# Two-layer graph network on one core: node stages that move two groups per transfer, load rows ahead, and begin the angle chain one turn earlier

## The chip, the cores and the metric

The kernel runs on one core of one Trainium2 chip. Its five engines are TensorE (PE, with its weight loads PEld), VectorE (DVE), ScalarE (ACT), GpSimd (POOL) and SyncE (SP), which here only issues transfers. The metric is the device time of one execution in microseconds. The median of three runs of the kernel before is 2985.8 us (2984.57 to 2990.55).

## The reference

There are 100,000 nodes of 160 features (64 scalars and 32 vectors of three components), padded to 100,352 rows, and 25,000 edges, padded to 25,088. Two layers follow each other.

```python
# layer 0
tp  = products of a two-layer perceptron of the edge with the gathered node row x[dst]
agg = segment_sum(tp, src, N) / 32
out_s = agg_s @ W_out_s + s @ W_skip0        # silu of 64, sigmoid gates of 32
out_v = agg_v @ W_out_v + v @ W_skip1        # gated by them
x = layernorm(x + concat(silu, gate * out_v))
# layer 1 (node_attr is one number per node)
agg = segment_sum(edge_feat(x[src]), dst, N) / sqrt(10)
angle = 0.1 * (agg_s @ W3) * node_attr / sqrt(96)
x = layernorm(x + cos(angle) * (x @ W_sc) + sin(angle) * (agg @ W2))
```

The output matrices of both layers are applied to the edge messages, ahead of the sum, so the node stage reads a row of 192 (layer 0) or 161 (layer 1) sums per node, in which column 0 of layer 1 is the raw angle.

## The kernel before, in words

Four stages run one after the other, and each engine has its own instruction stream with semaphores between them. An edge stage works on 98 pairs of 128-edge tiles. It gathers node rows, multiplies, and adds the messages to a table in HBM (`sums0`, `sums1`) by indirect DMAs that GpSimd issues (line 468). Each pair's scatter waits until the pair before has landed, and VectorE's line 904 waits for a landing too. In layer 0's edge stage SyncE also writes zeros into `sums1`, one transfer of 693 KB per pair (line 342).

A node stage works on 196 groups of 512 nodes: 128 partitions of J = 4 rows. A group needs its x rows (322 KB, line 391) and its sums (384 KB in layer 0, 322 KB in layer 1, line 395), and its result (322 or 320 KB) is stored by line 401. The x rows live in a ring of 16 slots (`node_x`). The sums live in a ring of 8 slots in layer 0 and 16 in layer 1 (`node_sums`). The same tile, read as `zeros`, is the source of the zero transfers. One semaphore per slot, `node_loaded`, counts both loads. SyncE issues the loads of a group 8 (layer 0) or 14 (layer 1) turns ahead, and the store three turns behind, in one order: loads of group s+lead, then store of group s-3. Each wait of that queue holds whatever is behind it. Every engine runs its node stage as a loop whose body is 16 turns written out (`run_turns`); the first 16 and the last 20 turns or so stand outside.

Work on a group in layer 0: TensorE transposes x (lines 710, 711: eight products), ScalarE copies the result out (826), TensorE adds the sums and multiplies by the skip weights (723, 725, 726), VectorE forms the scalars (1004), ScalarE gates (816, 819), VectorE applies gates (990), GpSimd adds x (496), VectorE takes the statistics (967, 977), GpSimd raises to the power -1/2 (481), ScalarE normalises (841).

In layer 1, VectorE multiplies the product by cos(angle) and adds x (1039), GpSimd multiplies the sums by sin(angle) (583), VectorE adds the two (1050). The angles are worked out by GpSimd for a batch of eight groups at once, in eight stages (lines 524 to 543) that are spread over turns 4 to 7 of the batch before. Stage 0 first waits for the loads of all eight groups. ScalarE takes the sines (833, 834) in turn 7, and GpSimd forms `by_sin` and `by_cos` (551 to 560) in turn 7 too, behind stage 7 and the power of line 481; line 1039 of the next batch waits for `by_cos`. Ahead of each node stage TensorE waits for the last scatters and runs four wide warming products (736).

## Time and profile before

| | us |
|---|---|
| median of three runs | 2985.8 |
| the profiled execution, whole | 2979.3 |
| its span, first to last instruction | 2977.5 |
| PE busy / PEld busy | 2391.6 / 2140.2 |
| DVE / ACT / POOL busy | 2054.8 / 1777.8 / 2097.9 |

The edge stage of layer 0 ends at about 975 us of the span, the node stage of layer 0 at about 1670 us, the edge stage of layer 1 at about 2334 us, and the node stage of layer 1 with the span. A busy share is an average over stages with different limits, so the stages have to be read one by one. "Idle before, releaser" names what ended the time in which an engine did nothing; "issue" stands for nothing that the trace shows.

### The profile page before, as it was taken

To read this page: it belongs to the slowest core of one execution; us is meant where nothing else is said; L and a number is where in the kernel's file an instruction comes from. 1 tells how busy PE (TensorE), PEld (TensorE's weight loads), DVE (VectorE), ACT (ScalarE), POOL (GpSimd) and SP (SyncE) were. 2 spreads that over 40 slices of the span, in tenths; PEclk is the share of its full clock that TensorE was granted. 3 is DMA by queue.
4 is the path that set the end of the run, shared out by engine and by line. 5 is a ranking of instruction groups with operands and counts; after the bars stand their busy time and mean duration, and the time that the engine had idled before them with its cause. 6 is when DMAs were issued, how large, how long until landed. Compare 5 with 4: busy or idle time off the path is not lost.

```text
span 2977.5 us, 70460 instructions
## 1 busy us (share of the span) xinstructions
PE 2391.6 (80%) x17068; PEld 2140.2 (72%) x17068; DVE 2054.8 (69%) x9619; ACT 1777.8 (60%) x4185; POOL 2097.9 (70%) x2128
## 2 busy tenths in 40 slices
PE   0038888888887899999999678788877699999997
PEld 0026676667666899999999566666666588888886
DVE  0025666666666588787777566666666499999998
ACT  0013333333333699899888544444444399999998
POOL 5026666666666577676676588787887489888888
PEclk9999999999999999999999799999999899999999
DMA  9976777777776899999988355555555799999995
GB/s 388 430 284 146 168 163 163 160 166 164 162 163 133 298 302 318 300 303 306 309 291 301 86 75 73 73 73 74 72 75 72 220 318 317 316 316 315 316 316 181
DMA packets 386844, 647.86 MB, mean 218 GB/s; under 512 B 124352, under 2 KB 213808, under 8 KB 382640
## 3 DMA queue, kind: packets, MB, share of 16 engines
q1 hardware_dynamic: 311472, 579.01, 58.8%
q0 software_dynamic: 75264, 67.79, 17.0%
q14 instruction: 87, 0.71, 0.1%
q8 instruction: 21, 0.34, 0.0%
HBM read 338.68 MB, written 307.92 MB: 217 GB/s over the span
## 4 chain that ended last, share of the span: by engine, by line
PE 25%; issue 21%; DMA 18%; DVE 11%; POOL 10%; ACT 6%; SPq 5%; another core or an unknown queue 2%; POOLq 1%; DVEq 0%; ACTq 0%
DMA sums<-acc,sidx 14%; PE wide L726 5%; PE wide L725 5%; PE wide L723 4%; SPq L342 4%; POOL sums L468 3%; PE wide L710 2%; PE wide L711 2%; DMA gidx<-in_dst_cols 2%; ACT node_y L841 2%; DVE wide L1039 2%; PE wide L639 2%; POOL got L453 2%; DVE node_stats L967 2%
## 5 line engine op out<-in xcount | busy, mean ns | idle before, releaser
L468 POOL DMA_INDIRECT sums<-acc,sidx x392 | 634.7, 1619 | 275.1 <-issue 100.1
L725 PE MATMUL wide<-w_skip_s,node_xT 128*128 128x96 f32 (+1 forms) x3136 | 585.3, 268 | 60.4 <-DVE node_y L1050 60.4
L726 PE MATMUL wide<-w_skip_v,node_xT 128*128 128x96 f32 x3136 | 630.2, 283 | 0.0
L725 PEld LDWEIGHTS wide<-w_skip_s,node_xT 128*128 128x128 f32 x3136 | 496.9, 192 | 100.2 <-issue 100.0
L481 POOL TENSOR_TENSOR node_rstd<-node_varp,minus_half 128x4 f32<-128x4 f32 x392 | 398.7, 1017 | 218.2 <-DVE node_varp L1024 167.1
L726 PEld LDWEIGHTS wide<-w_skip_v,node_xT 128*128 128x128 f32 x3136 | 478.9, 193 | 0.0
L639 PE MATMUL wide<-w_fc_in_s,hsT 128*128 128x288 f32 (+1 forms) x784 | 275.2, 434 | 250.2 <-DVE prod L947 122.9
L763 ACT ACTIVATE xs<-wide 128x448 f32<-128x448 f32 (+1 forms) x196 | 96.3, 491 | 594.9 <-PE wide L640 594.9
L826 ACT ACTIVATE node_xT<-wide 128x1024 f32<-128x1024 f32 x392 | 393.6, 1004 | 36.3 <-PE wide L711 36.3
L967 DVE BATCH_NORM_STATS2 node_stats<-node_y 128x6 f32<-128x160 f32 x1568 | 391.1, 312 | 0.1
L710 PE MATMUL wide<-ident,node_x 128*128 128x128 f32 x1568 | 365.2, 273 | 1.2 <-DMA node_sums<-sums 1.1
L711 PE MATMUL wide<-ident,node_x 128*128 128x128 f32 x1568 | 365.1, 273 | 0.0
L841 ACT ACTIVATE node_x<-node_y,node_shift,node_rstd 128x160 f32<-128x160 f32 x784 | 342.5, 511 | 13.0 <-DVE node_shift L1015 12.7
L841 ACT ACTIVATE node_y<-node_y,node_shift,node_rstd 128x160 f32<-128x160 f32 x784 | 342.1, 508 | 12.6 <-POOL node_shift L589 10.7
L453 POOL DMA_INDIRECT got<-in_x_rows,gidx x196 | 199.4, 1017 | 211.2 <-DMA gidx<-in_dst_cols 150.8
L639 PEld LDWEIGHTS wide<-w_fc_in_s,hsT 128*128 128x128 f32 x784 | 125.7, 196 | 292.7 <-DVE prod L934 116.9
L904 DVE TENSOR_TENSOR sidx<-move,key 128x2 int32<-128x2 f32 x196 | 31.5, 160 | 421.9 <-DMA sums<-acc,sidx 421.8
L496 POOL TENSOR_TENSOR node_y<-node_y,node_x 128x640 f32<-128x640 f32 x196 | 281.4, 1436 | 48.0 <-DVE node_y L990 31.9
L670 PE MATMUL wide<-hid,w_fc 64*64 64x256 f32 (+1 forms) x392 | 128.6, 408 | 208.3 <-DMA got<-in_x_rows,gidx 189.5
L1039 DVE SCALAR_TENSOR_TENSOR wide<-wide,by_cos,node_x 128x160 f32<-128x160 f32 x784 | 243.2, 380 | 43.5 <-POOL by_cos L560 41.2
L453 POOL DMA_INDIRECT got<-x_rows,gidx x196 | 197.0, 1005 | 78.5 <-issue 67.7
L583 POOL TENSOR_TENSOR node_sums<-node_sums,by_sin 128x640 f32<-128x640 f32 x196 | 246.1, 1256 | 5.2
(116 smaller groups left out, 5695.6 us busy)
## 6 DMA issues: line engine op xcount, KB each, us to landing
sums<-node_sums SPq DMA_DIRECT2D x32, 2376.0 KB, 54.6
node_sums<-sums SPq DMA_DIRECT2D x196, 384.0 KB, 5.3
sums<-node_sums SPq DMA_DIRECT2D x92, 693.0 KB, 4.0
node_x<-in_x_rows SPq DMA_DIRECT2D x196, 322.0 KB, 4.2
x_rows<-node_x SPq DMA_DIRECT2D x196, 322.0 KB, 4.0
node_x<-x_rows SPq DMA_DIRECT2D x196, 322.0 KB, 3.7
node_sums<-sums SPq DMA_DIRECT2D x196, 322.0 KB, 4.8
out_rows<-node_y SPq DMA_DIRECT2D x196, 320.0 KB, 3.5
```

What stands on the lines that cost most here:

```text
L453: nc.gpsimd.indirect_dma_start(L.got[b][:, a, S:S + ROW], None, L.rows, bass.IndirectOffsetOnAxis(ap=L.gidx[b][:, a:a + 1], axis=0)).then_ ...
L468: nc.gpsimd.indirect_dma_start(L.sums, bass.IndirectOffsetOnAxis(ap=L.sidx[b][:, a:a + 1], axis=0), L.acc[b][:, a, :], None, bounds_check= ...
L481: nc.gpsimd.tensor_tensor(node_rstd[b][:, :], node_varp[b][:, :], minus_half[:, 0:J], ALU.pow).then_inc(L.rstd_ready, 1)
L639: mm(pWX[:, a, 0:end], L.hsT[:, e], fc2_in_s[:, :], start=True, stop=True)
L710: nc.tensor.transpose(xt[:, j * P:(j + 1) * P], x[:, j, 0:P], ident[:, :])
L711: last = nc.tensor.transpose(xt[:, (J + j) * P:(J + j + 1) * P], x[:, j, D - P:D], ident[:, :])
L725: mm(o[:, j, 0:so], xT[:, j * P:(j + 1) * P], ws[:, 0:so], start=L.k == 1, stop=L.k == 1)
L726: last = mm(o[:, j, so:so + V3], xT[:, (J + j) * P:(J + j + 1) * P], wv[:, :], start=L.k == 1, stop=L.k == 1 or j % 2 == 1)
L826: f(node_xT[b][:, :], xt_psum[b][:, 0:XT], ACT.Copy).then_inc(L.xt_ready, 1)
L841: last = f(res[:, j, :], y[:, j, :], ACT.Identity, bias=node_shift[b][:, j:j + 1], scale=node_rstd[b][:, j:j + 1])
L967: last = nc.vector.bn_stats(node_stats[:, j, :], node_y[t.slot(Y_RING)][:, j, :])
L1039: last = v.scalar_tensor_tensor(o[:, j, :], o[:, j, :], by_cos[h.slot(2)][:, t.offset % BATCH, j:j + 1], L.x[b16][:, j, 0:D], ALU.mult, AL ...
```

## The change

A transfer now moves two groups. Rows are dealt out so that a partition holds eight consecutive rows, four of each group of the pair, and a transfer has 128 descriptors of twice the length. The x ring has eight slots of two groups, the sums ring four (layer 0) or eight (layer 1). `node_loaded` is split into `x_loaded` and `sums_loaded`. SyncE runs 98 turns; it issues the loads of pair u+4 (layer 0) or u+7 (layer 1) and the store of pair u-2. The x rows of the first 4 or 7 pairs are issued before SyncE waits for the last scatters (`load_x_ahead`). TensorE's transposes wait for x alone; in layer 0 its line 723 gets a wait of its own for the sums. In layer 1 the eight angle stages are issued in turns 3, 4 and 5 in place of 4 to 7, the sines in turn 6, and the first two factor stages of turn 7 stand ahead of the power of line 481, the third behind it.

```diff
-        node_loaded, node_stored = ring("node_loaded", RING), ring("node_stored", RING)
+        x_loaded, sums_loaded, node_stored = ring("x_loaded", TWOS), ring("sums_loaded", TWOS), ring("node_stored", TWOS)
...
+        TWOS, AHEAD = RING // 2, (4, 7)
...
+        def load_x(sp, L, two):
+            b = two.slot(TWOS)
+            sp.dma_start(L.x_two[b], two_groups(L.x_dram, two)).then_inc(L.x_loaded[b], 16)
...
             def turn(s):
+                u = s.plus(ahead)
+                if u.exists:
+                    if u.back(ahead):
+                        if u.back(TWOS):
+                            if L.k == 0:
+                                sp.wait_ge(L.stored[u.slot(TWOS)], 16 * u.plus(-TWOS).round + 16)
+                            else:
+                                sp.wait_ge(L.y_ready, 2 * (u.n - TWOS) + 2)
+                        load_x(sp, L, u)
+                    if L.k == 0 and u.back(slots):
+                        sp.wait_ge(L.t_ready, 2 * (u.n - slots) + 2)
+                        sp.wait_ge(L.o_done, 2 * (u.n - slots) + 2)
+                    sp.dma_start(L.agg_two[u.slot(slots)], two_groups(L.sums, u)).then_inc(L.sums_loaded[u.slot(TWOS)], 16)
+                u = s.plus(-2)
+                if u.exists:
+                    sp.wait_ge(L.norm_ready, 2 * u.n + 2)
+                    sp.dma_start(two_groups(L.out_dram, u), res_two[u.slot(len(res_two))]).then_inc(L.stored[u.slot(TWOS)], 16)
...
+            load_x_ahead(sp, nodes[0])
             for b in range(2):
                 sp.wait_ge(layers[0].scattered[b], 32 * (PAIRS // 2))
...
             sync_edges(sp, layers[1])
+            load_x_ahead(sp, nodes[1])
...
             def turn(s):
-                angle_stages(s, {4: (0,), 5: (3,), 6: (5,), 7: (7,)})
+                angle_stages(s, {3: (0,), 4: (3,), 5: (6,)})
+                factor_stages(s, (0, 1))
                 t = s.plus(-2)
                 if t.exists:
                     pool_rstd(pool, L, t)
-                angle_stages(s, {4: (1,), 5: (4,), 6: (6,)})
+                angle_stages(s, {3: (1,), 4: (4,), 5: (7,)})
+                factor_stages(s, (2,))
...
-                angle_stages(s, {4: (2,)})
+                angle_stages(s, {3: (2,), 4: (5,)})
...
+                    if L.k == 0:
+                        wait_apart(pe, of(L.sums_loaded, t), served(L, t))
...
-                t = s.plus(1)
+                t = s.plus(2)
                 if L.k == 1 and t.offset % BATCH == 0 and t.exists:
```

## Rows read from the trace of the kernel before

**Rows 1.** Engines by stretch: busy PE, PEld, DVE, ACT, POOL, PEclk, DMA share, GB/s.

```profile
1000.00:1640.00 640.00, 615.13 (x5181) 610.95 (x5180) 510.20 (x2776) 582.31 (x1295) 449.15 (x370) 0.99 0.91 304
2400.00:2900.00 500.00, 459.16 (x3841) 425.83 (x3840) 492.93 (x2082) 477.04 (x1161) 449.28 (x761) 1.00 0.95 317
```

**Rows 2.** Timeline, VectorE, layer-0 nodes: start us, length us, operation [idle before].

```profile
1255.78 0.56 DVE L1004 TENSOR_TENSOR node_t<-wide,node_sums 128x384 f32<-128x384 f32 x1 [0.53 <-PE wide L726]
1259.06 0.56 DVE L1004 TENSOR_TENSOR node_t<-wide,node_sums 128x384 f32<-128x384 f32 x1 [0.53 <-PE wide L726]
1263.58 0.55 DVE L990 SCALAR_TENSOR_TENSOR node_y<-node_gate,wide 128x384 f32<-128x384 f32 x1 [3.13 <-ACT node_x L841]
```

**Rows 3.** Waits of VectorE, layer-0 nodes: total us, times, longest us.

```profile
DVE node_mv L977 <- issue: 18.6, 10, 3.1
DVE node_y L990 <- ACT node_x L841: 19.3, 6, 3.4
DVE node_y L990 <- issue: 16.6, 4, 4.8
```

**Rows 4.** Timeline, VectorE, another loop return; then engines in that stretch.

```profile
1207.96 0.56 DVE L990 SCALAR_TENSOR_TENSOR node_y<-node_gate,wide 128x384 f32<-128x384 f32 x1 [4.85 <-issue]
1212.18 0.38 DVE L977 BATCH_NORM_AGGREGATE node_mv<-node_stats 128x2 f32<-128x6 f32 x4 [2.29 <-issue]
...
1208.00:1212.00 4.00, 3.34 (x28) 3.31 (x28) 1.89 (x6) 1.53 (x3) 1.43 (x1) 1.00 0.63 187
```

**Rows 5.** DMA view: instruction queue (packets, MB, share); one load (KB, landing us).

```profile
q14 instruction: 61, 0.50, 0.3%
...
node_sums<-sums SPq DMA_DIRECT2D x196, 322.0 KB, 4.8
```

**Rows 6.** Line 1039: its waits in all (us, times); then timeline.

```profile
  POOL by_cos L560: 41.2, 24
...
2556.81 1.27 DVE L1039 SCALAR_TENSOR_TENSOR wide<-wide,by_cos,node_x 128x160 f32<-128x160 f32 x4 [0.36 <-POOL by_cos L560]
```

**Rows 7.** Timeline, GpSimd, layer-1 nodes: stage 0; turn 7 of a batch.

```profile
2543.97 0.30 POOL L524 TENSOR_TENSOR angle_raw<-node_sums,node_x 128x32 f32<-128x32 f32 x1
2554.61 1.03 POOL L481 TENSOR_TENSOR node_rstd<-node_varp,minus_half 128x4 f32<-128x4 f32 x1
2556.51 0.27 POOL L560 TENSOR_TENSOR by_cos<-angle_cosine,node_x 128x32 f32<-128x32 f32 x1
```

**Rows 8.** Timeline, SyncE's queue, end of edges and start of nodes, layer 1; GpSimd.

```profile
2312.24 0.33 SPq L374 DMA_DIRECT2D geom<-in_edge_y  x1
2333.97 0.33 SPq L391 DMA_DIRECT2D node_x<-x_rows  x1
...
2350.47 0.29 POOL L524 TENSOR_TENSOR angle_raw<-node_sums,node_x 128x32 f32<-128x32 f32 x1 [18.41 <-DMA node_sums<-sums]
```

**Rows 9.** Timeline, VectorE, the same start; engines during five us of loading.

```profile
2355.53 1.27 DVE L1039 SCALAR_TENSOR_TENSOR wide<-wide,by_cos,node_x 128x160 f32<-128x160 f32 x4 [32.94 <-POOL by_cos L560]
...
2340.00:2345.00 5.00, 4.90 (x43) 4.50 (x42) 0.00 (x0) 2.05 (x2) 0.00 (x0) 1.00 1.04 405
```

**Rows 10.** Timeline, last pairs of layer-0 edges: VectorE, SyncE's queue, VectorE.

```profile
946.77 0.16 DVE L904 TENSOR_TENSOR sidx<-move,key 128x2 int32<-128x2 f32 x1 [1.61 <-DMA sums<-acc,sidx]
...
950.58 2.77 SPq L342 DMA_DIRECT2D sums<-node_sums  x2
...
955.89 0.16 DVE L904 TENSOR_TENSOR sidx<-move,key 128x2 int32<-128x2 f32 x1 [3.90 <-DMA sums<-acc,sidx]
```

**Rows 11.** Timeline, VectorE, last pair but one of layer-1 edges.

```profile
2321.63 0.16 DVE L904 TENSOR_TENSOR sidx<-move,key 128x2 int32<-128x2 f32 x1 [1.81 <-DMA sums<-acc,sidx]
```

**Rows 12.** Timeline, TensorE, start of layer-0 nodes; the page's group of it.

```profile
982.65 0.33 PE L710 MATMUL wide<-ident,node_x 128*128 128x128 f32 x1 [1.12 <-DMA node_sums<-sums]
...
L710 PE MATMUL wide<-ident,node_x 128*128 128x128 f32 x1568 | 365.2, 273 | 1.2 <-DMA node_sums<-sums 1.1
```

**Rows 13.** Chain that ended last, end of layer-0 nodes: start us, length.

```profile
1668.01 2.28 DMA x_rows<-node_x
```

More of the change, by code:

```diff
@@ L291, in build_gnn, with of @@
         by_sin = [sb("by_sin%d" % b, [P, BATCH, J]) for b in range(2)]
[L293 removed]
+        x_loaded, sums_loaded, node_stored = ring("x_loaded", TWOS), ring("sums_loaded", TWOS), ring("node_stored", TWOS)
         def served(L, t):
[L297 to L298 removed]
+            two = t.over(2)
+            earlier_layer = len(range(two.slot(TWOS), GROUPS // 2, TWOS)) if L.k == 1 else 0
+            return 16 * (two.round + 1 + earlier_layer)
+        def of(sems, t):
+            return sems[t.over(2).slot(TWOS)]
         def node_layer(k):
@@ L328, in build_gnn, with two_groups @@
         nodes = [node_layer(0), node_layer(1)]
-        def group(dram, turn, w):
-            return dram[0:NODES, :].rearrange("(g p j) w -> g p (j w)", p=P, j=J)[turn.n]
+        def two_groups(dram, turn):
+            return dram[0:NODES, :].rearrange("(g p j) w -> g p (j w)", p=P, j=2 * J)[turn.n]
         block = ctx.enter_context(nc.Block())
@@ L403, in sync_nodes @@
-            run_turns(sp, GROUPS, RING, lead, 3, turn)
-        def wait_stored(engine, L):
-            for b in range(RING):
-                engine.wait_ge(L.stored[b], 16 * (L.k + 1) * len(range(b, GROUPS, RING)))
+                u = s.plus(ahead)
[11 more added lines that the diff above has]
+                    sp.dma_start(L.agg_two[u.slot(slots)], two_groups(L.sums, u)).then_inc(L.sums_loaded[u.slot(TWOS)], 16)
@@ new lines, in turn, with load_x_ahead @@
+                u = s.plus(-2)
+                if u.exists:
+                    sp.wait_ge(L.norm_ready, 2 * u.n + 2)
+                    sp.dma_start(two_groups(L.out_dram, u), res_two[u.slot(len(res_two))]).then_inc(L.stored[u.slot(TWOS)], 16)
+            run_turns(sp, GROUPS // 2, TWOS, ahead, 2, turn)
+        def wait_stored(engine, L):
+            for b in range(TWOS):
+                engine.wait_ge(L.stored[b], 16 * (L.k + 1) * len(range(b, GROUPS // 2, TWOS)))
+        def load_x_ahead(sp, L):
+            for n in range(AHEAD[L.k]):
+                load_x(sp, L, Turn(0, n, TWOS, GROUPS // 2))
@@ L564, in angle_stages, with factor_stages @@
                 t = s.plus(BATCH - s.offset % BATCH)
-                if t.exists and s.offset % BATCH >= BATCH // 2:
+                if t.exists:
                     for stage in stages.get(s.offset % BATCH, ()):
                         angles(t, t.over(BATCH), stage)
+            def factor_stages(s, stages):
+                t = s.plus(1)
+                if t.exists and t.offset % BATCH == 0:
+                    for stage in stages:
+                        factors(t, t.over(BATCH), stage)
             def turn(s):
-                angle_stages(s, {4: (0,), 5: (3,), 6: (5,), 7: (7,)})
+                angle_stages(s, {3: (0,), 4: (3,), 5: (6,)})
+                factor_stages(s, (0, 1))
                 t = s.plus(-2)
@@ L577, in turn @@
                     a, h = t.slot(RING), t.over(BATCH)
-                    if t.offset % BATCH == 0:
-                        for stage in range(3):
-                            factors(t, h, stage)
                     fs = by_sin[h.slot(2)][:, t.offset % BATCH, 0:J].unsqueeze(2).to_broadcast((P, J, D))
```

44 lines of the change are left out of this document (14 added, 30 removed).

## Prediction, made before the result was known

> **What bounds the kernel now.** I read the stretches first, then the timeline of the engine that is full in each, then its waits, then the seams between stages. The page's overall shares mix four stages and say little.
>
> In layer-0 nodes (first row) TensorE is busy 615.13 of 640 us and VectorE 510.20; in layer-1 nodes VectorE is busy 492.93 of 500 us and TensorE 459.16 [rows 1]. The DMA engines are 91% and 95% busy in the two, but neither full engine waits for a load there. The reader is to see that a cheaper transfer is worth nothing by itself in a node stage: it would have to end a wait of TensorE in the one and of VectorE in the other.
>
> The layer-0 period is 3.28 us a group (1255.78 to 1259.06), so a loop of 16 would take 52.5 us. At each return of the loop VectorE stands still for some 3 to 5 us before its first instruction, and again a few instructions on [rows 2, 4]. There are ten such returns, with 19.3 + 16.6 us before line 990 and 18.6 us before line 977 [rows 3]. In that stretch the queue of kind "instruction" moves 61 packets of 8 KB, beside a data queue that keeps the DMA engines full [rows 5]. I read the stall as VectorE fetching its loop body again. It is the only large loss inside layer-0 nodes, and a transfer can touch it only by lengthening or shortening the fetch.
>
> In layer-1 nodes VectorE's one regular wait is line 1039 for `by_cos`: 41.2 us in 24 waits, of which the first is 32.94 us, at the start of the stage [rows 6, 9]. The other 23 are 8.3 us, 0.36 us each.
>
> **The change part by part.** The sum is made against the profiled execution: 2979.3 us with a span of 2977.5. The median shown is 2985.8, 6.5 us more; I carry the difference over to the median.
>
> Angle chain (turns 3 to 5, sines in turn 6, two factor stages ahead of line 481). The same instructions run, none is added. Before, in turn 7 the power of line 481 starts at 2554.61 and `by_cos` starts at 2556.51 and takes 0.27, and VectorE, ready at 2556.45, starts at 2556.81 [rows 6, 7]. After it, stage 7 (0.2 us) is gone from turn 7 and two stages of 0.25 us each from turn 6, of which about half reaches turn 7 as an earlier start; the order inside the turn does not change what stands before `by_cos` (square, by_sin, cosine, one power). Its end moves from 2556.78 to some 2556.33, just ahead of VectorE. What gets later is the power of turn 7 by some 0.4 us, then line 841 of that group; the next group's turn takes it up. ScalarE's sines move one turn forward into a turn where stage 7 ended over a microsecond before. Value: -8.3 us. Bounds: -8.3 and 0, as the margin is only 0.1 us.
>
> Start of layer-1 nodes. Stage 0 needs eight groups. Before, sixteen transfers of 322 KB (5.28 MB) are issued from 2333.97 on, and stage 0 starts at 2350.47, 16.5 us after the first [rows 8]. The DMA engines ran at 405 GB/s [rows 9], so 13.0 us is data and 3.5 us the rest. After, only the sums are left to load, four transfers of 644 KB, 2.64 MB: 6.5 + 3.5 = 10.0 us. From stage 0 on the chain to line 1039 at 2355.53 is serial and the same. TensorE's first products were done long before, so nothing else is late. Value -6.5 us; bounds -8.3 (half of 16.5) and -4.
>
> The x loads ahead are not free: in layer 1 seven transfers of 644 KB, 4.6 MB, are issued behind the last edge load (2312.24) [rows 8] and take 11.4 us at 405 GB/s, while scatters are in flight. Their landings are on the path, since line 904 waits for each [rows 11]. The nearest row is layer 0's own zero transfers: with two of 693 KB issued at 950.58 the landing kept VectorE 3.90 us in place of 1.61 [rows 10], 2.3 us for 1.39 MB, 1.15 us a transfer. Two landings fall into the 11.4 us (the one seen at 2321.63 and the one a pair, 6.2 us, before it), each at most as much delayed as that one: +4.6 us. Bounds 0 and 7.5 (all 4.6 MB at that rate).
>
> In layer 0 four x transfers (2.6 MB, 6.5 us) come right behind those two zero transfers. They lengthen a delay that is there by one transfer's worth: +1.2 us; bounds 0 and 4.3. In return the second group's transposes no longer wait 1.12 us for the shared semaphore [rows 12]: -1.1 us, as TensorE sets the pace from there on.
>
> Ends of the stages. The last store carries two groups, issued when the second is done: at the end of layer 0 the landing took 2.28 us for one [rows 13]; 322 KB more at 405 GB/s is 0.8 us, in both layers: +1.6 us; bounds 0 and 3.
>
> Steady node stages, transfers. Cost 0. In layer 0 the sums of a pair are issued when its older pair is read, seven groups or 23 us before use. In layer 1 a group takes 3.1 us (2082 instructions of VectorE, 13 a group, are 160 groups in 500 us [rows 1]). Stage 0 moves from 2543.97 [rows 7] to some 3.1 us before, and the last pair it needs is released by line 1050 three groups ahead of it: 9 us, against a landing of 4.8 us for 322 KB [rows 5] and perhaps 7 for the double. This cover of 2 us is the thinnest; the rival below prices its end. The extra wait and no-operation on TensorE in layer 0 stand behind eight transposes of 0.11 us each, and line 710, which already has such a pair in front, shows 1.2 us of idle in 1568 [rows 12]: 0. Behind it on TensorE stand lines 723 to 726 and then VectorE's line 1004, so if it were seen it would cost in each of 196 groups.
>
> Fetches of VectorE's loop. The change leaves its instruction count as it is, but each data descriptor in front of a fetch is twice as long. The stall before line 990 is 3.6 us on average (35.9 over 10) [rows 3]; the one of 2.29 us before line 977 at 1212.18 fell into a stretch where the DMA engines were 63% busy [rows 4], which I take for a fetch nearly without company. So 1.3 us of each is contention. It doubles at worst (+13 us over ten returns) and goes at best (-13 us). No row decides; I take 0, since the bytes per microsecond stay.
>
> Sum: -8.3 - 6.5 + 4.6 + 1.2 - 1.1 + 1.6 + 0 = -8.5 us. 2979.3 becomes 2970.8, and the median 2977.3.
>
> The Trainium skill, page "DMA: Bandwidth & Descriptors", section "Queues, rings and completion order", says that a DMA engine changes between queues only at the end of a whole packet of several descriptors. If that governs, doubling a descriptor doubles what a fetch waits for, which is the next rival's case; the 1.15 us that a zero transfer adds to a scatter agrees in kind.
>
> **The rivals.**
>
> Longer fetches (slower). A returning VectorE asks for its loop body while eight descriptors of 5 to 6 KB stand before it on each DMA engine in place of eight of 2.5 to 3 KB. For it: the stall is longer (4.85) where the data queue is full and shorter (2.29) where it is not [rows 4]. Against it: two of the ten waits apart, most are close to 3.1 us with the queue just as full [rows 2]. Price: +1.3 us on both stalls of each return, 26 us at the most, 13 in the middle; it decides from 0.9 us a return, where the sum reaches zero. Time: 2977.3 + 13 = 2990.
>
> The gains are used up (no change). Landings are delayed by the full 7.5 and 4.3 us, +6 over the sum: 2983. Or the sums of the double transfer land after more than 9 us, twice the 4.8 of rows 5: stage 0 at turn 3 then holds GpSimd some 0.6 us past its slack, VectorE's wait for `by_cos` comes back, and 8.3 us are lost again: 2986. For it: the DMA engines are 95% busy. Against it: only three transfers are then in flight.
>
> Shorter fetches (faster). Fewer, longer descriptors leave the DMA engines less busy at the same bytes, and the 1.3 us goes: 2964. For it there is only that loads alone ran at 405 GB/s while the mixed traffic reaches 304 and 317.
>
> **How the numbers follow.** A difference under 0.2% (6 us) is what the measurement can't tell from none. Forecast case (2973 to 2982) 0.45; gains used up 0.22; longer fetches 0.2; shorter fetches 0.13. The forecast case is faster by over 6 us four times in five, and the shorter fetches always; the used-up case is nearly all within 6 us; the longer fetches are slower by over 6 us for some 0.15 and within it for the rest. That gives faster 0.50, same 0.30, slower 0.20. The range runs from the shorter fetches at 2964 to just past the longer at 2993; the likeliest case's own is 2973 to 2982.
>
> **What would show each step.** Right: line 1039 with one wait for `by_cos`, of about 26 us; stage 0 about 10 us after the last scatter; line 904 at 3 to 4 us in the last two pairs of layer-1 edges; the waits of lines 990 and 977 at loop returns near 36 and 19 us in total. Wrong: 23 waits for `by_cos` still there; stall totals over 60 us (longer fetches) or near 40 (shorter); TensorE idle before line 723 in steady turns of layer 0; GpSimd idle before line 524.

## The result, and the profile after

The changed kernel takes 2991.5 us (median of 20 executions, 2983.4 to 2996.7) against 2985.1 for the kernel before (20 executions, 2974.1 to 2991.6). The ratio is 1.002, 95% interval 1.0011 to 1.0030: slower by some 6 us. The forecast was 2977, faster by 8.5. The profiled execution is 2991.2 us with a span of 2989.5, 12.0 more than the span before.

I took the span apart at marks of VectorE that both kernels have: in each layer the fourth-last and the last scatter index (line 904 before, 932 after) and the first node operation (1004 and 1032; 1039 and 1067), and the last node operation of line 1004 or 1032 in layer 0. A seam is the stretch in which one stage ends and the next begins.

| stretch | before us | after us | difference | predicted |
|---|---|---|---|---|
| to the fourth-last scatter index, layer 0 | 940.3 | 946.0 | +5.7 | 0 |
| the last three scatter intervals, layer 0 | 22.0 | 25.7 | +3.7 | +1.2 |
| last scatter index to first node operation, layer 0 | 24.0 | 23.0 | -0.9 | -1.1 |
| layer-0 nodes, first to last operation of that line | 672.4 | 686.7 | +14.3 | 0 |
| on to the fourth-last scatter index, layer 1 | 644.1 | 644.0 | -0.1 | +0.8 |
| the last three scatter intervals, layer 1 | 18.9 | 27.5 | +8.6 | +4.6 |
| last scatter index to first node operation, layer 1 | 33.9 | 26.3 | -7.6 | -6.5 |
| layer-1 nodes, to the end | 622.0 | 610.2 | -11.8 | -8.3 and +0.8 |

The first line is no effect of the change. Over all profiled kernels of this study that mark lies between 939.2 and 954.6, with no order by what was changed. It is why a difference of single spans says little here, and why stages are compared below.

**Layer-0 nodes.** First the engines by stretch, in the columns of [rows 1]:

```profile
1000.00:1640.00 640.00, 608.69 (x5058) 606.31 (x5058) 496.72 (x2702) 568.52 (x1258) 437.76 (x361) 0.98 0.90 296
2400.00:2900.00 500.00, 467.85 (x3916) 433.87 (x3914) 500.00 (x2120) 483.08 (x1183) 457.38 (x774) 1.00 0.90 323
...
1160.00:1162.00 2.00, 1.44 (x14) 1.20 (x12) 0.00 (x0) 1.16 (x3) 0.00 (x0) 1.00 0.99 412
1162.00:1164.00 2.00, 0.00 (x0) 0.00 (x0) 0.00 (x0) 0.00 (x0) 0.00 (x0) 1.00 0.27 112
1164.00:1166.00 2.00, 1.09 (x8) 1.09 (x9) 1.70 (x6) 0.00 (x0) 1.00 (x1) 0.95 0.02 4
1166.00:1168.00 2.00, 2.00 (x10) 2.00 (x10) 1.71 (x12) 1.73 (x4) 0.83 (x2) 0.50 0.34 50
1168.00:1170.00 2.00, 2.00 (x15) 2.00 (x15) 1.68 (x11) 1.71 (x6) 2.00 (x2) 0.69 0.87 218
1170.00:1172.00 2.00, 2.00 (x18) 2.00 (x18) 1.89 (x10) 2.00 (x6) 1.42 (x3) 1.00 1.01 343
```

Beside the first two rows of before, TensorE has lost busy time in layer 0 (615.13 to 608.69) and VectorE too, and in layer 1 VectorE is now full, 500.00 of 500. The two-microsecond windows are one loop return. From 1162 to 1164 nothing runs on any engine. From 1166 to 1168 TensorE gets through 10 matrix products, at a granted clock of 0.50, the lower of its two levels (1.2 of 2.4 GHz); in the last row, back at 1.00, through 18.

The same return on VectorE's timeline (start, length, operation, idle before):

```profile
1158.54 0.16 DVE L1052 TENSOR_SCALAR node_varp<-node_mv 128x4 f32<-128x4 f32 x1
1164.30 0.55 DVE L1018 SCALAR_TENSOR_TENSOR node_y<-node_gate,wide 128x384 f32<-128x384 f32 x1 [5.60 <-issue]
...
1166.53 0.38 DVE L1005 BATCH_NORM_AGGREGATE node_mv<-node_stats 128x2 f32<-128x6 f32 x4 [0.29 <-issue]
```

The waits of VectorE in 1000 to 1640 (total, times, longest):

```profile
DVE node_y L1018 <- issue: 52.6, 10, 5.8
DVE node_mv L1005 <- issue: 4.1, 10, 0.7
```

The DMA view of the same stretch, the instruction queue and two of the loads:

```profile
q14 instruction: 58, 0.48, 0.3%
...
node_sums<-sums SPq DMA_DIRECT2D x90, 768.0 KB, 5.7
node_x<-in_x_rows SPq DMA_DIRECT2D x90, 644.0 KB, 7.8
```

Set these beside [rows 3]. VectorE's stalls at returns add up to 57 us after and 54.5 before, nearly the same, yet the stage is 14.3 us longer. What changed is their shape: two stalls a return (3.6 and 1.9 us on average) have become one of 5.3 with 0.4 behind it. The instruction queue carries as many packets of 8 KB as before (58, and 61 in [rows 5]). The start of each of these packets is in the trace. Before, the first one starts 1.3 us into the stall (0.9 to 1.6) and the second 2.8 to 5.8 us behind it; after, the first starts 3.2 us in (2.7 to 3.8) and the second 2.4 to 2.5 us behind it, in nine of the ten returns of each kernel. VectorE goes on 2.0 to 2.2 us after the start of the first packet in 18 of the 20 returns. So the wait ahead of the first packet grew by 1.9 us, and the second packet now comes in time but for 0.4 us, which accounts for two stalls becoming one.

TensorE, the engine that sets the pace here, can hide a part of each stall. Its waits for VectorE in that stretch, after:

```profile
PE wide L751 <- DVE node_y L1018: 31.3, 10, 3.7
```

And in the kernel before:

```profile
PE wide L723 <- DVE node_y L990: 24.9, 19, 2.8
```

So 24.9 us of the stalls reached TensorE before and 31.3 after: 6.4 us more. The rest is its clock. I summed, over the 320 windows of 2 us from 1000 to 1640, the share of the full clock that wasn't granted: 3.4 us before (two of the ten returns), 13.6 us after (eight of them), 10.2 us more. 6.4 + 10.2 = 16.6 against the 14.3 measured; the two terms are not independent, and 2.3 us of them are not accounted for.

**The seams.** VectorE's timeline: the last two scatter indices of each layer, which wait for the landing of an earlier scatter (they answer [rows 10, 11]), and the first node operation of layer 1:

```profile
962.54 0.16 DVE L932 TENSOR_TENSOR sidx<-move,key 128x2 int32<-128x2 f32 x1 [4.80 <-DMA sums<-acc,sidx]
971.70 0.16 DVE L932 TENSOR_TENSOR sidx<-move,key 128x2 int32<-128x2 f32 x1 [3.93 <-DMA sums<-acc,sidx]
...
2342.64 0.16 DVE L932 TENSOR_TENSOR sidx<-move,key 128x2 int32<-128x2 f32 x1 [6.19 <-DMA sums<-acc,sidx]
2353.00 0.16 DVE L932 TENSOR_TENSOR sidx<-move,key 128x2 int32<-128x2 f32 x1 [5.99 <-DMA sums<-acc,sidx]
...
2379.32 1.27 DVE L1067 SCALAR_TENSOR_TENSOR wide<-wide,by_cos,node_x 128x160 f32<-128x160 f32 x4 [25.36 <-POOL by_cos L580]
```

The x loads that SyncE's queue issues ahead of them in layer 1:

```profile
2335.36 5.54 SPq L390 DMA_DIRECT2D node_x<-x_rows  x7
```

GpSimd's stage 0, which answers [rows 8]:

```profile
2374.27 0.29 POOL L544 TENSOR_TENSOR angle_raw<-node_sums,node_x 128x32 f32<-128x32 f32 x1 [10.95 <-DMA node_sums<-sums]
```

In layer 1 each of the two landings behind the seven x loads costs VectorE 6.0 to 6.2 us in place of 1.81 [rows 11], 4.2 and 4.4 us more. GpSimd's wait for the sums is 10.95 us in place of 18.41 [rows 8]; the first node operation waits 25.36 us in place of 32.94 [rows 9].

**Layer-1 nodes.** The page's group of that line (busy us, mean ns, idle before it):

```profile
L1067 DVE SCALAR_TENSOR_TENSOR wide<-wide,by_cos,node_x 128x160 f32<-128x160 f32 x784 | 247.1, 403 | 26.1 <-POOL by_cos L580 25.4
```

One wait for `by_cos` is left of the 24 in [rows 6], the first of the stage. The period is 3.07 us a group at every group, 49.1 us for 16, where before every eighth group took 3.5 us and 16 took 50.0.

### The profile page after: what moved, and what is told of

Read it like the earlier page. It is cut to its first block, busy times and chain, and to the rows that moved or that the text cites. A ratio compares the mean times of both kernels' runs of the same rounds, so it can differ in the third digit from the quotient of the medians.

```text
span 2989.5 us, 68868 instructions
## 1 busy us (share of the span) xinstructions
PE 2405.5 (80%) x17068; PEld 2155.5 (72%) x17068; DVE 2052.7 (69%) x9619; ACT 1777.4 (59%) x4185; POOL 2096.2 (70%) x2128
## 4 chain that ended last, share of the span: by engine, by line
PE 27%; DVE 20%; issue 18%; DMA 18%; POOL 6%; SPq 5%; ACT 3%; another core or an unknown queue 2%; POOLq 1%; DVEq 1%; ACTq 0%
DMA sums<-acc,sidx 15%; DVE wide L1067 7%; PE wide L754 5%; PE wide L753 5%; DVE node_stats L995 5%; PE wide L751 4%; POOL sums L487 4%; SPq L350 4%; DVE node_mv L1005 3%; PE wide L736 2%; PE wide L737 2%; PE wide L665 2%; POOL got L472 2%; DMA gidx<-in_dst_cols 2%
## 5 line engine op out<-in xcount | busy, mean ns | idle before, releaser
L854 ACT ACTIVATE node_xT<-wide 128x1024 f32<-128x1024 f32 x392 | 393.3, 1004 | 36.7 <-PE wide L737 36.4
L472 POOL DMA_INDIRECT got<-in_x_rows,gidx x196 | 199.6, 1018 | 210.4 <-DMA gidx<-in_dst_cols 151.7
L472 POOL DMA_INDIRECT got<-x_rows,gidx x196 | 196.7, 1004 | 79.1 <-issue 67.6
## 6 DMA issues: line engine op xcount, KB each, us to landing
node_x<-in_x_rows SPq DMA_DIRECT2D x98, 644.0 KB, 7.8
x_rows<-node_x SPq DMA_DIRECT2D x98, 644.0 KB, 6.8
node_x<-x_rows SPq DMA_DIRECT2D x98, 644.0 KB, 4.5
node_sums<-sums SPq DMA_DIRECT2D x98, 644.0 KB, 5.6
```

Source lines behind the costliest of these rows:

```text
L472: nc.gpsimd.indirect_dma_start(L.got[b][:, a, S:S + ROW], None, L.rows, bass.IndirectOffsetOnAxis(ap=L.gidx[b][:, a:a + 1], axis=0)).then_ ...
L854: f(node_xT[b][:, :], xt_psum[b][:, 0:XT], ACT.Copy).then_inc(L.xt_ready, 1)
```

## The experiments

Eighteen kernels ran. The ratios are to the kernel before on the same chip. The theory at the outset (A) was that the return of VectorE's layer-0 loop is dearer because of the two-group transfers; the rivals were the length of a descriptor, the bytes in front of the fetch, and the x loads ahead.

### Short descriptors, same transfers

```
-            L.x_two = [node_x[:, 2 * b:2 * b + 2, :, :].rearrange("p b j w -> p (b j w)") for b in range(TWOS)]
+            L.x_two = [node_x[:, 2 * b:2 * b + 2, :, :].rearrange("p b j w -> p b (j w)") for b in range(TWOS)]
...
-            return dram[0:NODES, :].rearrange("(g p j) w -> g p (j w)", p=P, j=2 * J)[turn.n]
+            return dram[0:NODES, :].rearrange("(g b p j) w -> g p b (j w)", b=2, p=P, j=J)[turn.n]
```

The sums and the stores likewise.

> The changed kernel with the rows dealt out as before: a transfer still moves two groups, but with 256 descriptors of half the length. Theory A (a fetch of VectorE's loop waits for the descriptors in front of it, so their length counts): the ten waits before the first instruction of VectorE's loop body in layer-0 nodes fall from 5.2 us back to about 3.6 each, and the kernel is some 12 to 17 us faster than the changed one, 8 to 10 us under the kernel before. Theory B (the number of bytes in front of the fetch counts, whatever their cut): the waits stay at 5.2 us and the time is that of the changed kernel, 6 us over the kernel before.

2997.1 us, ratio 1.0019 (1.0002 to 1.0036), as the changed kernel. Line 1018 waits 53.6 us in ten times, at most 5.8, as with long descriptors, and layer-0 nodes take 689.4 us. Halving every descriptor made nothing better. In the prediction I had weighed a rule of the Trainium skill, page "DMA: Bandwidth & Descriptors", section "Queues, rings and completion order": an engine changes queues only at the end of a whole packet. This run speaks against descriptor length as its handle here; how descriptors are grouped into packets it does not show.

### One-group transfers inside the changed kernel

```
- sp.dma_start(L.x_two[b], two_groups(L.x_dram, two)).then_inc(L.x_loaded[b], 16)
+ for h in range(2):
+     sp.dma_start(L.x_two[b][:, h, :], two_groups(L.x_dram, two)[:, h, :]).then_inc(L.x_loaded[b], 16)
```

The sums and stores likewise, waits counting 32.

> The changed kernel with every two-group transfer issued as two one-group transfers back to back (half the descriptors and half the bytes each; order of the queue, rings and row layout otherwise as changed). Theory A and B both: waits at loop returns back to about 3.6 us if the size of a transfer or descriptor is the cause. Theory C (the burst is the cause: two groups' loads issued together, at whatever size): the waits stay at 5.2 us. Expected by A: 8 to 10 us under the kernel before.

2985.9 us, ratio 0.9982 (0.9967 to 0.9997). Layer-0 nodes take 673.7 us, against 686.7 with two-group transfers and 672.4 before. VectorE's wait rows of it:

```profile
DVE node_y L1021 <- issue: 46.1, 10, 5.1
DVE node_mv L1008 <- issue: 3.6, 10, 0.6
```

And TensorE's:

```profile
PE wide L754 <- DVE node_y L1021: 24.8, 10, 3.0
```

A return is stalled 0.65 us less, TensorE's idle is back at 24.8 us, and the clock that was not granted falls from 13.6 to 6.8 us. So some 13 of the 14.3 us in layer-0 nodes belong to two groups in one transfer, and with the run before it: to the bytes of a transfer, not the length of its descriptors. Each figure is one profile; with the layer-0 loop in this place, the four kernels with two-group transfers lie at 684.6 to 689.4 us and the three with one-group transfers at 672.4 to 677.6, so the size is good to some 5 us and its sign is plain.

The packets of the instruction queue say what is behind it. The first starts, on average over ten returns, 1.3 us into the stall in the kernel before, 2.5 us here, 3.2 us in the changed kernel and 3.3 us with short descriptors. The same bytes issued as two transfers back to back delay it by 1.2 us, and as one transfer by 0.7 us more. The stalls stay in one piece here too, so what joined them is not the size of a transfer but, as far as these starts show, that the loads are issued in pairs; that was not tried by itself.

### The angle chain alone

```
- angle_stages(s, {4: (0,), 5: (3,), 6: (5,), 7: (7,)})
+ angle_stages(s, {3: (0,), 4: (3,), 5: (6,)})
+ factor_stages(s, (0, 1))
```

And its other calls, in the kernel before.

> The kernel before with only the angle chain moved (turns 3 to 5, sines in turn 6, two factor stages ahead of the power). If the gain of layer-1 nodes comes from the chain alone, the 23 waits for by_cos vanish and with them 0.47 us in each of 24 batches: 11 us under the kernel before. If the double transfers had a part in it: less, and waits of GpSimd for loads in turn 3.

2981.6 us, ratio 0.9975 (0.9958 to 0.9993), -7.5 us. Layer-1 nodes take 613.2 us in place of 622.0 and have no wait for `by_cos` after the first. But GpSimd now has a wait that was not there, for the one-group sums:

```profile
POOL angle_raw L524 <- DMA node_sums<-sums: 14.1, 17, 1.5
```

It lengthens the rounds of 16 groups, which take 49.1 to 50.0 us here and 2.5 us more in ten rounds than at the flat 49.1 of the changed kernel. That one has no such wait in that stretch. I had looked for the wait with the double transfer; it came with the loads of the kernel before. The size of a transfer is not what avoids it: the kernel with one-group transfers issued in pairs has no such wait either, and 49.1 us in every round. So pairing the loads is worth some 2.5 us once the chain begins early; which part of the pairing does it is not shown.

Layer-0 nodes take 677.6 us in this run, with VectorE's program and the transfers of layer 0 as in the kernel before (672.4): single profiles of this stage differ by that much.

### VectorE's layer-0 loop halved

```
-            run_turns(dve, GROUPS, RING, 4, 3, turn)
+            run_turns(dve, GROUPS, Y_RING, 4, 3, turn)
```

In layer 0 of the changed kernel, with VectorE's wait for the sums left out there (TensorE's products carry it).

> The changed kernel with VectorE's loop of layer-0 nodes written out over 8 turns in place of 16 (its wait for the sums, which TensorE has waited for already, is dropped, so that no slot of 16 is named). Theory: the stalls are fetches of a loop body that is longer than what VectorE holds; at half the length they vanish, and 4.9 us of each of ten returns, 49 us, are gained against the changed kernel: about 2942 us. Rival (the stall is a wait inside the pipeline that the trace doesn't name, or the price of the branch): it stays, and comes twice as often.

3026.4 us, ratio 1.0119 (1.009 to 1.0148): a miss, and the most telling one. Layer-0 nodes fell to 639.6 us. But the layer-1 loop, of which not a letter was changed, now stalls, and layer-1 nodes take 682.3 us in place of 610.2. VectorE's waits from 2400 to 3000:

```profile
DVE wide L1066 <- PE wide L754: 31.3, 26, 2.7
DVE node_y L1077 <- issue: 23.9, 10, 3.3
DVE wide L1066 <- issue: 11.2, 3, 4.2
```

The instruction queue in the same stretch:

```profile
q14 instruction: 57, 0.47, 0.2%
```

In the changed kernel that queue moves 11 packets from 2400 to 2970. All that had changed for the layer-1 loop is its place: 340 instructions earlier in VectorE's program. I counted them in the built programs, where each is 64 bytes: the layer-0 node loop lies at instructions 605 to 963 in both kernels, the layer-1 one at 1590 to 1901, here at 1250 to 1561. That gave a new theory: what counts is not only the length of a loop body but how many stretches of 128 instructions, 8 KB, it touches. One packet of the instruction queue is 8 KB too (0.48 MB in 58 packets).

### The x loads ahead, left out and spread

Left out: SyncE issues the first x rows behind its edge loop.

> The changed kernel without load_x_ahead (SP issues the first x rows after its edge loop, as in the kernel before; two-group transfers and the early angle chain stay). Theory 'bytes beside the scatters': VectorE's three last L932 intervals return to about 6.2 to 6.6 us in both layers (after: 9.94, 9.16, 6.27 and 10.56, 10.36, 6.13), -12.1 us in all, while the starts of the node stages give back what they had gained (+0.8 and +7.5 us), so -3.8 us against the changed kernel, 2987. Rival 'the intervals are longer for another reason' (a slower stage end that has nothing to do with the x loads): intervals stay near 10 us and the time rises to about 3000.

2993.5 us beside 2993.3 of the kernel before, ratio 1.0002 (0.999 to 1.0013), so -5 us to the changed kernel's ratio, where -4 was expected. The last two indices wait 2.09 and 1.85 us:

```profile
2342.03 0.16 DVE L929 TENSOR_TENSOR sidx<-move,key 128x2 int32<-128x2 f32 x1 [2.09 <-DMA sums<-acc,sidx]
2348.24 0.16 DVE L929 TENSOR_TENSOR sidx<-move,key 128x2 int32<-128x2 f32 x1 [1.85 <-DMA sums<-acc,sidx]
```

The seam of layer 1, from the third-last index to the first node operation, takes 45.6 us here, 47.2 in the changed kernel and 46.2 before; that of layer 0 takes 38.8, 42.2 and 39.5. Loading ahead thus costs 3.4 us in layer 0 and 1.7 in layer 1, after all that it saves; with every x load behind the scatters the two seams together are 1.3 us shorter than before the change.

Spread, with these lines ahead of each first x load:

```
+                pair = PAIRS - 4 + (n * 3) // AHEAD[L.k]
+                sp.wait_ge(layers[L.k].scattered[pair % 2], 32 * (pair // 2 + 1))
```

> The changed kernel, but each first x load is issued behind the landing of one of the last three scatter pairs, in place of all of them in a row. Theory 'bytes beside the scatters': the x loads no longer stand in front of a scatter that VectorE waits for; the intervals return to under 7.5 us (-6 to -10 us of the 12.1) and the start of layer 1's nodes keeps most of its 7.5 us: -5 to -9 us against the changed kernel, 2982 to 2986. Rival 'any x load beside a scatter costs the same 4 us': the intervals come to about the same sum and the time stays at 2991.

2990.7 us, ratio 0.999 (0.9976 to 1.0005). Only the last index of layer 1 still waits long (4.26 us in place of 5.99; the one before it 1.98 in place of 6.19). The seams take 41.2 and 43.1 us, 5 us less than in the changed kernel and, in layer 1, 3.1 less than before the change. So it is the x loads in front of a scatter that is waited for which delay it. Against no loads ahead at all, spreading them gains 2.5 us in layer 1 and loses 2.4 in layer 0. That loading ahead is a gain is shown for layer 1 alone.

### The loops moved by 39 instructions

```
+            for i in range(39):
+                v.memset(pad[:, i:i + 1], 0.0)
...
             dve_nodes0(dve, nodes[0])
+            for i in range(39, 78):
+                v.memset(pad[:, i:i + 1], 0.0)
```

> The changed kernel with 39 tiny memsets ahead of VectorE's layer-0 code and 39 more between its layer-0 node loop and its layer-1 edge loop: nothing else changes than where VectorE's loop bodies lie in its program. The layer-0 node loop (359 instructions of 64 bytes) then lies in 3 stretches of 128 instructions and not in 4; the layer-1 node loop stays in 3. Theory 'placement': no fetch wait at the ten returns of the layer-0 loop, its rounds of 16 groups fall from 57.5 to about 52.5 us, PE's granted clock stays 1.00 there, -49 us: 2942. Theory 'length': a body of 359 instructions is fetched anew wherever it lies: rounds stay 57.5 us, time 2991 (+2 for the memsets).

2952.3 us, ratio 0.9859 (0.9836 to 0.9881). Engines of this kernel from 1000 to 1640:

```profile
1000.00:1640.00 640.00, 639.76 (x5456) 639.52 (x5455) 531.64 (x2881) 611.70 (x1345) 466.84 (x385) 1.00 0.94 312
```

VectorE's timeline at about the time of the return shown above:

```profile
1155.40 0.56 DVE L1033 TENSOR_TENSOR node_t<-wide,node_sums 128x384 f32<-128x384 f32 x1 [0.53 <-PE wide L755]
1158.69 0.56 DVE L1033 TENSOR_TENSOR node_t<-wide,node_sums 128x384 f32<-128x384 f32 x1 [0.53 <-PE wide L755]
1161.97 0.56 DVE L1033 TENSOR_TENSOR node_t<-wide,node_sums 128x384 f32<-128x384 f32 x1 [0.53 <-PE wide L755]
```

The instruction queue from 1000 to 1640:

```profile
q14 instruction: 12, 0.10, 0.0%
```

TensorE is busy 639.76 of 640 us at the full clock. The period is 3.28 us without a break, 52.5 us for each 16 groups, in place of 57.5; layer-0 nodes take 639.6 us in place of 686.7. The instruction queue moves 12 packets and not 58, 4.6 fewer at each of the ten returns: it was the loop body of 359 instructions (22 KB) that was fetched anew each time, with some more around it (4.6 packets are 38 KB). No wait was removed and no instruction of the loop changed.

The same in the kernel before with the angle chain, and in the kernel before alone:

> The kernel before with the early angle chain (as in the experiment with that part alone) and the same 78 memsets. Theory 'placement': the ten returns of the layer-0 loop lose nothing, -31 us (3.1 us at each return) on top of the -7.5 us of the angle chain: 2951 against 2990 for the kernel before; together with the padded changed kernel it shows what two-group transfers are worth without the fetches: the two differ by the contention at the ends (+12.1) less the starts (-8.3), so the padded changed kernel about 4 us slower. Theory 'length': 2982.

2956.4 us, ratio 0.9877 (0.9855 to 0.9898), 5 us above what was expected and some 4 above the padded changed kernel, where I had it 4 below (the two intervals overlap): the padding took the fetches from both (639.6 us in either), but the paired loads keep their gain in layer 1, where this one waits for the sums, 16.3 us of GpSimd in 19 waits. From the fourth-last scatter index of layer 0 to the end both profiles take 2001.2 us, so the 4 us are not shown to be more than noise.

> The kernel before with the same 78 memsets and nothing else: the ground on which the change can be seen without fetch waits. Placement: layer-0 nodes 640 us in place of 672, -33 us, and no angle chain gain: about 2993 - 33 + 2 = 2962, ratio 0.990. If the three parts of the change are additive, the padded changed kernel (ratio 0.9859) is then some 10 to 12 us faster than this one: -8 angle chain, -8 start of layer 1, +9 contention, -3 in layer 1's steady rounds. Rival 'the fetch waits of the kernel before cost nothing since other work catches up': ratio above 0.995.

2953.3 us, ratio 0.9892 (0.987 to 0.9915). The kernel before had lost 32.8 us to its own returns (672.4 us of layer-0 nodes, here 639.6). The padded changed kernels of the next two tests ran on this same chip in 2945.8 and 2945.1, so without fetches the change has the sign that was forecast and is worth some 7 us by the medians. The intervals touch (0.9854, to 0.9884, against 0.9892, from 0.987), and from the fourth-last scatter index of layer 0 to the end the profiles differ by 0.5 to 3 us (2004.1 here, 2001.0 to 2003.6 in the five padded changed kernels that have no stalls and issue their loads as the change does), so the size is open between 1 and 8 us.

### Controls of the placement

Eight kernels, the padded changed kernel with other counts in front (and the rest behind, so that the layer-1 loop stays where it does not stall). First 30:

> A control of the placement: the padded changed kernel with 30 memsets in place of 39 ahead of the layer-0 code, and 48 in place of 39 behind its node loop (so that all from there on lies where it lay). The layer-0 node loop then starts at instruction 635 and ends at 993: 5 instructions ahead of a multiple of 128, so it touches 4 stretches of 128 again. Theory 'placement, in stretches of 128 instructions (8 KB)': the ten returns stall as in the changed kernel, layer-0 nodes take 687 us in place of 640, time 2991 + 4 us at most, ratio 1.002. Rival 'the memsets or a finer or other boundary did it' (the delay at the start, the distance from some other address): the stalls stay gone, or go in part, since 9 instructions of 39 are little: time 2952 to 2965.

2945.8 us, ratio 0.9854 (0.9824 to 0.9884): no stalls, where my count said four stretches. The theory in that exact form fell. Then 16 and 60:

> The padded changed kernel with 16 memsets ahead of the layer-0 code and 62 behind its node loop: the layer-0 node loop lies at instructions 621 to 979. Theory 'stretches of 128 instructions that start 5 to 18 off my count' (the bounds that the starts 605, 635, 644 of this loop and 1250, 1590, 1668 of the layer-1 loop leave): still 4 stretches, so the ten returns stall as in the changed kernel: layer-0 nodes 687 us, ratio 1.002. Rival 'any shift of the code removes the stalls': 640 us, ratio 0.986.

> The same with 60 in front and 18 behind: the loop lies at 665 to 1023. Theory 'stretches of 128': its end now crosses into a fourth stretch, so the stalls are back: layer-0 nodes 687 us, ratio 1.002. Rival 'a single address that the start must have passed' (somewhere between 605 and 635, as far as 30 and 39 in front tell): no stalls, 640 us, ratio 0.986.

With 16: 2945.1 us, ratio 0.9861 (0.9844 to 0.9879), no stalls, so the shift of 5 to 18 that I had read out of the runs was wrong. With 60: 3004.2 us, ratio 1.0055 (1.0037 to 1.0073), the stalls are back and longer. VectorE's waits there, layer-0 nodes:

```profile
DVE node_t L1033 <- PE wide L755: 108.4, 153, 21.6
DVE node_y L1019 <- issue: 58.7, 10, 6.1
```

So it isn't a matter of moving far enough: moving further loses it all again, 59 us between two kernels that differ in 44 tiny memsets put in front or behind. I then fitted a rule of 128 with one free number and tested both of its edges:

> 15 memsets in front (63 behind): the layer-0 node loop lies at 620 to 978. Fitted rule (3 stretches of 128 instructions hold a loop, 4 don't; boundaries 18 instructions earlier than counted): the first instruction after the loop's start falls one short of a boundary, 4 stretches, stalls at all ten returns, layer-0 nodes 687 to 700 us, about 2991 to 3004. Rival 'the edge lies anywhere between 0 and 16': most likely no stalls here, 640 us and 2945.

> 42 in front (36 behind): the loop lies at 647 to 1005. Fitted rule: its end is the last instruction of the third stretch: no stalls, layer-0 nodes 640 us, about 2945. Rival 'stretches of another size': the edge is anywhere between 39 and 60, either result.

> 43 in front (35 behind): the loop lies at 648 to 1006. Fitted rule: its end is the first instruction of a fourth stretch: stalls at all ten returns, layer-0 nodes 687 to 700 us, about 2991 to 3004. Rival 'stretches of another size': no stalls, as with 42.

Each ran once. 15 in front: 2945.4 us, no stalls (expected: stalls). 42: 2995.8 us, stalls (expected: none). 43: 3004.4 us, stalls, as expected. Both edges were wrong by one to a few instructions. The last two ask for the period alone:

> 94 memsets in front (64 more than with 30, which had no stalls) and 112 behind, so the layer-0 node loop lies at 699 and the layer-1 node loop 128 further than in the other padded kernels. Theory 'stretches of 128 instructions': 64 on is the other half of the period: stalls at the ten returns of layer 0, layer-0 nodes 687 to 700 us; none in layer 1. Rival 'stretches of 64': no stalls, 640 us. The 128 further memsets may cost up to 8 us beside the stalls, which the durations of the stages leave out.

> 158 memsets in front (128 more than with 30) and 48 behind: the layer-0 node loop lies at 763. Theory 'stretches of 128 instructions': the same place in its period as with 30: no stalls, layer-0 nodes 640 us, none in layer 1 either. Rival 'one range of addresses': 763 lies beyond the starts 647, 648 and 665 that stall, so stalls and 687 to 700 us.

94: 2996.4 us, layer-0 nodes 684.6 us, stalls. 158: 2950.4 us, 639.6 us, none. Their rows for line 1033 and, where there is one, line 1019, first with 94, then with 158:

```profile
DVE node_t L1033 <- PE wide L755: 80.3, 147, 1.8
DVE node_y L1019 <- issue: 52.1, 10, 5.7
```

```profile
DVE node_t L1033 <- PE wide L755: 92.7, 177, 1.8
DVE node_t L1033 <- issue: 9.8, 17, 0.9
```

Both came as a period of 128 instructions has it, and a period of 64 or one good range of addresses is out. Where the loop lies, and what happens (layer-0 nodes, us):

| instructions in front | loop | layer-0 nodes | packets of the instruction queue, 1000 to 1640 |
|---|---|---|---|
| 0 (changed kernel) | 605 to 963 | 686.7 | 58 |
| 15 | 620 to 978 | 639.6 | 12 |
| 16 | 621 to 979 | 639.6 | 13 |
| 30 | 635 to 993 | 639.6 | 12 |
| 39 | 644 to 1002 | 639.6 | 12 |
| 42 | 647 to 1005 | 697.9 | 57 |
| 43 | 648 to 1006 | 697.7 | 57 |
| 60 | 665 to 1023 | 699.8 | 57 |
| 94 | 699 to 1057 | 684.6 | 58 |
| 158 | 763 to 1121 | 639.6 | 12 |

This reads as three stretches of 8 KB held, which a body of 359 instructions can just fit, and a fourth that is not. The good range is at least 25 and at most 41 starts wide (620 to 644, within 606 to 646), where that reading gives 28. It is a reading of the placements: what holds the stretches no trace shows.

Where the edges lie can be said more closely. My count takes in branch labels, 49 of the 1984 entries of VectorE's built program, 42 of them ahead of the layer-0 body and 46 ahead of the layer-1 body. Counted without them, the layer-0 body lies at 564 to 920 plus the instructions in front. The layer-1 body starts at 1545, at 1623 or 1751 in the padded kernels (none stalled) and at 1205 with the layer-0 loop halved (stalled); it has 310 instructions. Boundaries at 576, 577 or 578 and every 128 instructions from there then put each of the placements that stalled on four stretches and each of the others on three, in both layers. By this, 12 to 39 instructions in front are good. It was fitted after the runs, and none tested it.

### Everything together

The padded changed kernel with the x loads spread.

> The padded changed kernel with the first x loads issued behind the landings of the last three scatter pairs: the version that should beat all others. Additive: padded 2952, less what the gating gave without padding (ratio 0.999 against 1.002, -9 us by the medians, -5 by the marks in the traces): 2943 to 2948, ratio 0.983 to 0.985. Rival 'the gating gained nothing, its ratio was noise': 2952, ratio 0.986.

2940.4 us, ratio 0.9844 (0.982 to 0.9869), 47 us under the kernel before and the fastest of all. The seams take 39.0 and 43.0 us, where the padded kernel with 30 in front, on the same chip, has 42.4 and 47.0, and the medians differ by 5.4 us. The gains add up as far as this shows; the intervals of the two ratios overlap, the seams are 7.4 us shorter.

## Why the prediction was wrong

The step that failed is "Fetches of VectorE's loop", where I wrote "No row decides; I take 0". It was 14.3 us off, the most of all terms, and turned the sign. Three things were wrong in it.

*What was doubled.* I asked whether a longer descriptor makes the fetch wait longer. Short descriptors in two-group transfers stall as long, one-group transfers less: some 13 of the 14.3 us. It is the bytes issued together that stand in front of the fetch: its first packet starts 1.3 us into the return in the kernel before, 2.5 us with one-group transfers in pairs, 3.2 us with two groups in one. "The bytes per microsecond stay" was right (304 and 296 GB/s) and beside the point. The 1.3 us of contention was also badly read: it set the average of the first stalls, 3.6 us, against one second stall of 2.29 us, and the second stalls average 1.86 us [rows 3], so 2.29 us says nothing of a fetch without company. And the bound of +13 us counts one stall a return, where the rival "Longer fetches" counts two, 26 us; the measured 14.3 lies between.

*What a stall costs.* I priced it by VectorE's stall time, and named totals over 60 us as the sign of longer fetches. The total became 57, 2.2 more than before. The loss lies with TensorE, which sets the pace: of nearly the same stalls 6.4 us more reached it when they came in one piece, and its granted clock fell to the lower level after eight of ten returns in place of two (after an idle of 3.48 us in the one shown), which costs 10.2 us more over the stage. A clock term was nowhere in the sum.

*What a stall is.* I took the return's fetch for given. It was 32.8 us of the kernel before, and 39 instructions in front of the loop remove it whole.

The rival "Longer fetches" had the place and, at 2990, the time; its mechanism, descriptors twice as long, is what the first experiment refuted. That its time fits is luck in part: the misses of the other terms, +5.6 us at the seams and -5.2 in layer 1 and the ends, cancel.

The other terms, from the table: "Start of layer-1 nodes" -6.5, measured -7.6: right. "Layer-0 first transposes" -1.1, measured -0.9: right. "Angle chain" -8.3, measured -8.8 alone (622.0 to 613.2): right in mechanism; its bound of -8.3 was too tight, since each late turn cost 0.45 us of period (50.0 against 49.1 over two of them) and not only the 0.36 us of idle that the wait rows show. The x loads ahead were mis-sized: in layer 1 +4.6 with an upper bound of 7.5, measured +8.6; in layer 0 +1.2, measured +3.7. I took the rate from zero transfers of 1.39 MB that had cost a landing 2.3 us; seven loads issued in a row cost two landings 4.2 and 4.4 us. "Ends of the stages": the last store of layer 0 landed in 2.97 us against 2.28 [rows 13], +0.7 for the 0.8 expected. "Steady node stages, transfers. Cost 0" held for what it feared: the thin cover was too thin for the loads of the kernel before, not for the pairs, which spare layer 1 some 2.5 us. Of the rival "gains used up", the wait for the sums did not come with the change; the delayed landings did.

Sum of the table without its first line: +6.2 us, and the medians differ by 6.4.

What stays open: what it is in the paired loads that delays a fetch's first packet by 1.2 us even when the transfers are no larger; why the clock fell after some idles and not after others; and whether the boundaries at 576 to 578, counted without labels, hold for other programs.

## What to carry to other kernels

If an engine stands still for some microseconds at each return of a loop and the queue of kind "instruction" moves packets then, look at where the loop body lies in the engine's program before you touch its data: shift it with a few harmless instructions in front and measure at several shifts. Any edit that adds or removes instructions ahead of such a loop can win or lose this by accident, which is worth more here (33 to 60 us) than most edits are meant to bring; so compare two versions only with their loops placed alike. And a transfer moved ahead should be issued behind the landing it would delay, not in one row with all the others, and be compared with not moving it at all.

## What the runs showed of the hardware

- A loop of VectorE with 359 instructions of 64 bytes runs its ten returns without a fetch or with one, by its place alone, with a period of 128 instructions (starts 635 and 763 don't stall, 699 does): layer-0 nodes 639.6 us or 684.6 to 699.8. A loop of 312 did not stall at 1590, 1668 or 1796 and did at 1250.
- A return that fetches costs 4.6 packets of the instruction queue (46 over ten returns), and of VectorE 5.2 to 5.9 us in one piece while two-group transfers are on their way, 4.6 us with one-group ones in pairs, and 3.6 and 1.9 us in two pieces in the kernel before. The Trainium skill, page "Runtime: NRT & Kernel Launch", section "Instruction fetch mechanics", says that a taken branch whose target is outside the two pages held forces a fetch before execution can go on. The stalls agree in kind. The blocks it gives are 256 instructions; packets of 0.48 MB / 58 = 8 KB and the period of 128 measured here are half of that, and the measurement decides.
- TensorE's granted clock was 0.50 in the window that followed an idle of 3.48 us, and 1.00 again four microseconds later. Where its ten waits were 3.0 us at the longest, the clock that was not granted in 640 us added up to 6.8 us, where they reached 3.7, to 13.6 us; in the padded kernels without stalls it was 1.00 throughout, until the end of the stage from 1628 on. The length of one idle does not decide it: in the changed kernel the clock fell after an idle of 2.58 us and not after one of 3.04.
- Seven transfers of 644 KB issued in 5.5 us delay two scatters' landings in a row, by 4.2 and 4.4 us; issued behind the scatters' landings they delay one by 2.4.
